# A recurrence with routed experts: projections under the tanh, products ahead of the low products, exponentials a step later, other routing groups at the end

## What was changed

Three banks hold the projections instead of two (the expert products keep one, and get two of the three when the recurrence ends), and the first four matmuls of a projection are issued after the low products, three steps ahead. The expert product moves ahead of the low products. The exponentials and the conversions of x get other places in ScalarE's order, and the conversions of the experts spread over more steps. Tables are made after steps 56 and 62 in place of 60, in fewer or other steps, and the counting on of a table is a function of its own.

```diff
-ENDS = (4, 8, 12, 16, 20, 24, 28, 32, 36, 40, 44, 48, 52, 56, 60, 64)
-TABLES = (12, 20, 28, 36, 44, 52, 60, 64)
+ENDS = (4, 8, 12, 16, 20, 24, 28, 32, 36, 40, 44, 48, 52, 56, 60, 62, 64)
+TABLES = (12, 20, 28, 36, 44, 52, 56, 62, 64)
...
+SLOW = 20
+CHOOSE = {n: r for r, n in enumerate(ENDS)}
+RANK_LATE = {n + 1: r for r, n in enumerate(ENDS) if n < SLOW}
+RANK = {n: r for r, n in enumerate(ENDS) if n >= SLOW}
+PLACE = {n + (2 if n < SLOW else 1): r for r, n in enumerate(ENDS)}
+
+
+PART_A = {12: 14, 62: 63, 64: 65}
+PART_B = {12: 15, 62: 63, 64: 65}
+PART_C = {12: 15, 62: 63, 64: 66}
+PART_D = {12: 16, 62: 63, 64: 66}
+COPY = {12: 17, 62: 64, 64: 67}
+COUNT_ON = {12: 18, 52: 56, 62: 64}
+for _n in TABLES:
+    PART_A.setdefault(_n, _n + 1)
+    PART_B.setdefault(_n, _n + 2)
+    PART_C.setdefault(_n, _n + 3)
+    PART_D.setdefault(_n, _n + 3)
+    COPY.setdefault(_n, _n + 4)
+    COUNT_ON.setdefault(_n, _n + 5)
...
+    _n = TABLES[ROUND_OF[_q]]
+    STEP.append(max(STEP[-1] + 1 if STEP else 0, _n + (10 if _n < SLOW else 9)))
...
-PART_A = {n + 2: j for j, n in enumerate(TABLES)}
-PART_B = {n + 3: j for j, n in enumerate(TABLES)}
-PART_C = {n + (5 if n < 60 else 3): j for j, n in enumerate(TABLES)}
-PART_D = {n + (6 if n < 60 else 4): j for j, n in enumerate(TABLES)}
-COPY = {n + (7 if n < 60 else 5): j for j, n in enumerate(TABLES)}
-
-CHOOSE = {n: r for r, n in enumerate(ENDS)}
-RANK = {n + 1: r for r, n in enumerate(ENDS)}
-PLACE = {n + 2: r for r, n in enumerate(ENDS)}
...
+X_HIGH = {0: 2}
+X_LOW = {1: 2}
+for _u in range(3, T // 2):
+    X_HIGH[2 * _u - 5 if _u % 2 else 2 * _u - 6] = _u
+    X_LOW[2 * _u - 4 if _u % 2 else 2 * _u - 5] = _u
 
 RB = 14
 RO = 8
 RP = 3
+XP = 3
+NA = 3
...
-        acc = [ps(f"acc{i}", [P, 512]) for i in range(2)]
+        acc = [ps(f"acc{i}", [P, 512]) for i in range(NA)]
         hTp = [ps(f"hTp{k}", [P, 512]) for k in range(KC)]
         tTp = ps("tTp", [P, 512])
-        py = [ps(f"py{i}", [P, 512]) for i in range(2)]
+        py = ps("py", [P, 512])
...
+        made, made_before = banks([py], [py, acc[(T - 1) % NA], acc[(T - 2) % NA]], T + 2)
...
-                if t % 2 == 0 and t // 2 + 2 < T // 2:
-                    x_high(t // 2 + 2)
-                if 3 <= t < 11:
-                    experts_high(t - 3)
-                if 12 <= t < 20:
-                    if t % 2 == 0:
-                        bias_high((t - 12) // 2)
-                    else:
-                        bias_row((t - 12) // 2)
+                if t in X_HIGH:
+                    x_high(X_HIGH[t])
+                if t - 1 in CHOOSE and t < T:
+                    exps(CHOOSE[t - 1])
+                if 3 <= t < 17 and t % 4 in (3, 0):
+                    experts_high((t - 3 + 1) // 2 if t % 4 == 0 else (t - 3) // 2)
+                if 2 <= t < 18 and t % 4 == 2:
+                    bias_high((t - 2) // 4)
+                if 4 <= t < 20 and t % 4 == 0:
+                    bias_row((t - 4) // 4)
                 q = TILE_AT.get(t + 1)
                 if q is not None:
                     tile_high(q)
-                if t in CHOOSE:
-                    exps(CHOOSE[t])
+                if t == T:
+                    exps(CHOOSE[T])
...
-                dve.wait_ge(e_ready, r + 1)
-                summed = link(V.reduce_sum(ex_sum[:, lo:hi], ex[:, lo:hi, :], AX.X))
                 dve.wait_ge(rank_ready, r + 1)
                 ranked = link(V.scalar_tensor_tensor(out=oh_rank[:, lo:hi, :], in0=p_rank[:, 0:n, :], scalar=float(E * CAP),
                                                      in1=oh[:, lo:hi, :], op0=ALU.add, op1=ALU.mult))
                 if ENDS[r] in TABLES:
                     count(TABLES.index(ENDS[r]))
+                dve.wait_ge(e_ready, r + 1)
+                summed = link(V.reduce_sum(ex_sum[:, lo:hi], ex[:, lo:hi, :], AX.X))
+                dve.wait_ge(v_chain, ranked)
+                added = link(V.reduce_sum(rank_of[:, lo:hi], oh_rank[:, lo:hi, :], AX.X))
+                if r + 1 < len(ENDS):
+                    V.tensor_tensor(cum[:, :], cum[:, :], oh_sum[:, :], ALU.add).then_inc(cum_ready, 1)
                 dve.wait_ge(v_chain, summed)
...
+                dve.wait_ge(v_chain, added)
...
+            def count_on(j):
+                n = FIRST[j + 1] - FIRST[j]
+                step(V.tensor_scalar(capped[:, :], tiles_upto, float(n), None, ALU.min))
+                step(V.scalar_tensor_tensor(out=newly[:, :], in0=tiles_before[:, :], scalar=float(n),
+                                            in1=capped[:, :], op0=ALU.min, op1=ALU.subtract))
+                link(V.tensor_tensor(done_plus[:, :], done_plus[:, :], newly[:, :], ALU.subtract))
+                step(V.scalar_tensor_tensor(out=tile_on[:, :], in0=newly[:, :], scalar=float(-P), in1=tile_on[:, :],
+                                            op0=ALU.mult, op1=ALU.add))
+                if j + 1 == FINAL:
+
+                    step(V.tensor_scalar(done_plus[:, :], done_plus[:, :], (P - 1.0) / P, None, ALU.subtract))
...
             x_low(1)
-            for t in range(LAST + 2):
-                q = TILE_AT.get(t - 1)
-                if q is not None:
-                    finish(q)
+            for t in range(LAST + 1):
                 if t < T:
                     h_low(t)
-                if t % 2 and (t + 3) // 2 < T // 2:
-                    x_low((t + 3) // 2)
-                if 3 <= t < 11:
-                    experts_low(t - 3)
-                if 12 <= t < 20 and t % 2 == 0:
-                    bias_low((t - 12) // 2)
+                if t in copy and t < T:
+                    table_copy(copy[t])
+                if t in X_LOW:
+                    x_low(X_LOW[t])
+                if 5 <= t < 21 and t % 4 == 1:
+                    experts_low((t - 5) // 2)
+                    experts_low((t - 5) // 2 + 1)
+                if 3 <= t < 19 and t % 4 == 3:
+                    bias_low((t - 3) // 4)
                 if t in CHOOSE:
                     choose(CHOOSE[t])
+                if t in copy and t >= T:
+                    table_copy(copy[t])
                 if t in PLACE:
                     place(PLACE[t])
-                if t in PART_A:
-                    table_a(PART_A[t])
-                if t in PART_B:
-                    table_b(PART_B[t])
-                if t in PART_C:
-                    table_c(PART_C[t])
-                if t in PART_D:
-                    table_d(PART_D[t])
-                if t in COPY:
-                    table_copy(COPY[t])
-                if COPY.get(t - 1) == FINAL:
+                if t in on and on[t] < FINAL:
+                    count_on(on[t])
+                if t in part_a:
+                    table_a(part_a[t])
+                if t in part_b:
+                    table_b(part_b[t])
+                if t in part_c:
+                    table_c(part_c[t])
+                if t in part_d:
+                    table_d(part_d[t])
+                if t == COPY[T] + 2:
                     table_skips()
                 q = TILE_AT.get(t + 1)
                 if q is not None:
                     tile_low(q)
+                q = TILE_AT.get(t)
+                if q is not None:
+                    finish(q)
...
-            def project(t):
-                a, u, cols = acc[t % 2], t // 2, slice(t % 2 * P, (t % 2 + 1) * P)
+            def project_begin(t):
+                a, u, cols = acc[t % NA], t // 2, slice(t % 2 * P, (t % 2 + 1) * P)
+                if t >= NA:
+
+                    pe.wait_ge(h_ready, t - NA + 1)
+                    if t > NA:
+                        pe.wait_ge(lg_ready, t - NA)
                 mm(a[:, 0:HW], two_ones[:, :], b_parts[:, :], start=True)
                 pe.wait_ge(xhi_ready, u)
-                for k in range(KC):
-                    mm(a[:, 0:D], x_hi[u % 2][:, k, cols], wx_hi[:, k, :])
-                    mm(a[:, 0:D], x_hi[u % 2][:, k, cols], wx_lo[:, k, :])
+                mm(a[:, 0:D], x_hi[u % XP][:, 0, cols], wx_hi[:, 0, :])
+                mm(a[:, 0:D], x_hi[u % XP][:, 0, cols], wx_lo[:, 0, :])
+                mm(a[:, 0:D], x_hi[u % XP][:, 1, cols], wx_hi[:, 1, :])
+
+            def project_end(t):
+                a, u, cols = acc[t % NA], t // 2, slice(t % 2 * P, (t % 2 + 1) * P)
+                mm(a[:, 0:D], x_hi[u % XP][:, 1, cols], wx_lo[:, 1, :])
                 pe.wait_ge(xlo_ready, u)
                 for k in range(KC):
-                    last = mm(a[:, 0:D], x_lo[u % 2][:, k, cols], wx_hi[:, k, :])
+                    last = mm(a[:, 0:D], x_lo[u % XP][:, k, cols], wx_hi[:, k, :])
                 if t % 2:
                     last.then_inc(x_done, 1)
...
             def product(q, at):
-                qp, a = q % RP, py[q % 2][:, 0:D]
+                qp, a = q % RP, made[q][:, 0:D]
                 cols = bass.ds(at, D)
-                if q >= 2:
-                    pe.wait_ge(t_o, q - 1)
+                if made_before[q] is not None:
```

(129 more changed lines are left out.)

## The program it belongs to

```python
h = tanh(h @ Wh + x[:, t] @ Wx + b)              # 64 steps, h is 128 x 256
logits = h @ router_w.T + router_b               # 8 experts
weight, e = max(softmax(logits)), argmax(logits)
out = x + weight * (h @ expert_w[e].T + expert_b[e])
```

## The kernel as it stood

| what | value |
|---|---|
| median time | 257.18 us |
| profiled execution: its time, its span | 256.27 us, 254.5 us |
| TensorE busy, 8 to 65 us / 65 to 100 / 100 to 187 | 42.94 of 57 / 32.67 of 35 / 86.45 of 87 us |
| TensorE busy and granted clock, 187 to 206.3 us | 14.45 of 19.3 us, 0.81 |
| TensorE busy and granted clock, 206.3 to 238 us | 29.89 of 31.7 us, 0.90 |
| mean record of a matmul acc<-whr_hi,hh | 284 ns |
| GpSimd scatters of rows / of results | 64 of 1014 ns / 71 of about 990 ns |

### Profiler output for the unedited kernel

The page is one execution under the profiler, slowest core; times in us unless marked ns, Lnnn a source line. Parts: engine busy times, 40 slices in busy tenths (PEclk is TensorE's granted clock), DMA queues, the critical chain, the costliest instruction groups (busy, mean ns, idle before and its releaser), DMA issues.

```text
span 254.5 us, 5872 instructions
## 1 busy us (share of the span) xinstructions
PE 213.9 (84%) x1744; PEld 202.4 (80%) x1744; DVE 167.7 (66%) x692; ACT 108.2 (43%) x395; POOL 140.8 (55%) x168
## 2 busy tenths in 40 slices
PE   7877776876899899999999999999995879799600
PEld 4776666765899799999999999999985879799500
DVE  1636665666678568777877787687867746699600
ACT  3456665655544444454445544544432112233100
POOL 8000426153366717675765767576757676677760
PEclk9999999999999999999999999999998567999965
DMA  6999796482997699789969996962695887988210
GB/s 221 415 375 384 215 325 171 174 281 100 306 323 275 209 352 345 280 273 359 329 262 287 391 356 211 354 243 108 222 365 199 280 335 253 301 257 248 92 56 0
DMA packets 31669, 66.98 MB, mean 263 GB/s; under 512 B 4241, under 2 KB 13077, under 8 KB 31510
## 3 DMA queue, kind: packets, MB, share of 16 engines
q1 hardware_dynamic: 22692, 40.52, 49.1%
q0 software_dynamic: 8528, 25.70, 26.5%
q10 hardware_dynamic: 420, 0.40, 0.4%
HBM read 38.75 MB, written 28.77 MB: 265 GB/s over the span
## 4 chain that ended last, share of the span: by engine, by line
PE 71%; DVE 10%; ACT 8%; issue 4%; DMA 2%; POOL 2%; ACTq 0%; DVEq 0%; POOLq 0%
PE acc L700 33%; PE py L700 24%; PE hTp L738 7%; PE tTp L781 4%; ACT rows L424 3%; DVE tile_out L659 2%; PE prk L700 2%; POOL out L376 2%; PE hTp L781 1%; DMA bias<-b 1%; ACT x_hi L417 1%; DMA out<-tile_out,tile_id 1%; DVE hl L526 1%; ACT hh L433 1%; DVE be_parts L539 1%
## 5 line engine op out<-in xcount | busy, mean ns | idle before, releaser
L365 POOL DMA_INDIRECT sorted_rows<-rows,slot x64 | 64.9, 1014 | 67.0 <-DVE slot L579 49.3
L376 POOL DMA_INDIRECT out<-tile_out,ring x53 | 52.7, 994 | 32.8 <-DVE tile_out L659 19.7
L659 DVE SCALAR_TENSOR_TENSOR tile_out<-py,ring 128x256 f32<-128x256 f32 x71 | 34.3, 483 | 25.3 <-PE py L700 24.4
L526 DVE TENSOR_TENSOR hl<-hTp,hh 128x128 fp32r<-128x128 f32 x128 | 31.0, 283 | 19.6 <-ACT hh L433 19.6
L433 ACT CAST hh<-hTp 128x128 fp32r<-128x128 f32 x128 | 27.8, 269 | 33.6 <-PE hTp L738 33.6
L463 ACT CAST hs_hi<-tTp 128x256 fp32r<-128x256 f32 x51 | 19.0, 373 | 52.9 <-PE tTp L781 52.9
L700 PE MATMUL py<-we_lo,hs_hi 128*128 x142 | 38.8, 292 | 0.0
L700 PE MATMUL py<-we_hi,hs_hi 128*128 x142 | 38.7, 292 | 0.0
L738 PE MATMUL hTp<-ident,rows 128*128 128x128 f32 x128 | 25.8, 283 | 14.4 <-ACT rows L424 14.4
L700 PE MATMUL acc<-whr_hi,hh 128*128 128x264 f32 (+1 forms) x128 | 33.9, 284 | 0.5 <-ACT hh L433 0.5
L700 PE MATMUL acc<-whr_lo,hh 128*128 128x264 f32 (+1 forms) x128 | 33.9, 285 | 0.0
(11 more groups left out here) (117 smaller groups left out, 473.9 us busy)
## 6 DMA issues: line engine op xcount, KB each, us to landing
ring<-sorted_rows SPq DMA_DIRECT2D x71, 264.0 KB, 5.6
rows<-x SPq DMA_DIRECT2D x16, 512.0 KB, 7.8
xg<-xT SPq DMA_DIRECT2D x15, 512.0 KB, 5.2
sorted_rows<-filler SPq DMA_DIRECT2D x8, 264.0 KB, 8.1
ring<-weT SPq DMA_DIRECT2D x1, 2048.0 KB, 11.7
sorted_rows<-rows,slot POOLq DMA_INDIRECT x64, 5.4
out<-tile_out,ring POOLq DMA_INDIRECT x53, 2.8
xg<-xT SPq DMA_DIRECT2D x1, 384.0 KB, 5.5
```

What stands on the lines that cost most here:

```text
L365: pool.indirect_dma_start(out=srt[:, :], out_offset=bass.IndirectOffsetOnAxis(ap=slot[:, t:t + 1], axis=0), in_=rows[v][:, s, :], in_offse ...
L376: pool.indirect_dma_start(out=out_rows, out_offset=bass.IndirectOffsetOnAxis(ap=index, axis=0), in_=tile_out[q % RO][:, :], in_offset=None ...
L526: V.tensor_tensor(hl[:, k, :], hTp[k][:, 0:P], hh[:, k, :].bitcast(F32), ALU.subtract).then_inc(lo_ready, 1)
L659: V.scalar_tensor_tensor(out=tile_out[q % RO][:, :], in0=py[q % 2][:, 0:D], scalar=tile_in[q % RB][:, COL_W:COL_W + 1], in1=tile_in[q % RB ...
```

## Expected

Bounds: the recurrence's chain to about 65 us, TensorE from 100 to 187 us, GpSimd's scatters at the end. Sum: 257 - 7 - 4 - 2 + 5 - 4 = 245 us, 8 in 10 between 237 and 252.

## Timing with the edit

Run time went down by 1.3%.

The changed kernel takes 253.91 us (median of four runs, 252.16 to 254.94) against 257.2 us: a ratio of 0.987, 95% interval 0.983 to 0.992. It is faster by 1.3%; 245 us was forecast, with 237 to 252 as the range.

The account below looks back on a forecast made before the run.

Parts of the forecast that it names:

- the early steps: Recurrence up to about 65 us, a chain through one step: 7 us saved over 21 steps, 4 us by later exponentials.
- the tail: From 187 us to the end: routing 62 and 64 apart and counting on later gives GpSimd work sooner, 4 us gained.
- the full stage: From 100 to 187 us, TensorE full: no work removed, 0.14 us left open in some 35 steps, 5 us lost.
- plain step: Up to about 65 us, a step without the exponential's wait: 2.49 us, about 0.47 us less after the change, 2.0 us.
- 2 us from gaps: Gaps in the stretch up to 100 us: the change was to gain another 2 us there.
- the exponential alone: Up to about 65 us: issuing the exponential later saves about 0.8 us in each of five steps, 4 us.
- The strongest way to the other side: VectorE and ScalarE hold early steps, one product bank costs 0.2 us a step from 100 us: 260 us; slower 0.05.

## Review

### Why the prediction was wrong

**The main cause.** The change gained 15 us in the early steps and in the tail and lost 12.1 us between them (and 1.1 us before step 1), because the new order of TensorE's matmuls leaves TensorE waiting in nearly every step that carries a tile. From step 22 to step 63 the recurrence took 132.9 us against 120.8. With both orders put back from step 22 on, and all else of the change kept, the kernel took 242.3 us against 253.9 for the whole change and about 257 before it, and a step from 30 to 63 took 2.96 us, as before the change (2.97), against 3.29 with it. With the product alone behind the low products again it took 245.5 us and 3.08 us a step, most of the way; with the whole projection alone behind the transposes again 265.1 us and 3.56 us a step, worse than the whole change.

**The step that failed: the price of the full stage.** The prediction said that only four matmuls would cover the tanh and the end of the last matmul, leaving 0.14 us open in some 35 steps, 5 us. That mechanism was right, its size too small, and a second one was put at nothing:

- The opening at the tanh is larger. From the last of the four matmuls to the first one behind the transposes it took 0.47 us in one step and 0.54 in the next, against 0.26 with the product back under the tanh: 0.21 to 0.28 us, not 0.14. In front of the transposes 0.16 and 0.23 us of it are open; the rest lies between the two transposes, which the sum left out (they took 0.44 us where 0.38 is unhindered). With the product alone put back a step became 0.21 us shorter (3.29 to 3.08).
- A second opening was left out. Moving four of seven projection matmuls out from behind the transposes leaves three to cover the casts of h. From the low part of x to the second matmul of the recurrence it took 0.52 us, and 0.36 with all seven back: 0.16 us in a plain step. The prediction counted these four matmuls only as a gain for the early chain. With the whole projection put back as well a step became another 0.12 us shorter (3.08 to 2.96), less than 0.16, in part because in steps with a table two small matmuls stand in this opening and fill it.

Together that is 0.33 us a step from 30 to 63 in place of 0.14; against the kernel before those 33 steps lost 10.4 us. The other 1.7 us went in steps 22 to 30, in the stretch where the prediction hoped for 2 us from gaps. In sum, 3 us of loss was forecast from step 22 to 63 and 12.1 was measured: the whole distance between 245 and 253.9 us.

**What was right.** Early, where the recurrence is a chain, the forecast was 11 us and steps 1 to 22 gave 10.0. Its parts were split otherwise: the exponential alone, moved in the kernel before, gave 2.8 us there and not 4, since only four steps were long and not five, and VectorE's low part of h then held the next step by 0.31 us; the rest, 7.2 us by difference, belongs to the projections under the tanh and the other conversions, which no run took apart. A plain step fell to 2.16 us and not to 2.0, about the 0.16 us of the second opening.

The tail gave 5.0 us for the 4 forecast, from the last tanh to the end 60.7 us against 65.8. GpSimd began 39 scatters there in place of 42: 34 of results in both, 5 of rows in place of 8. Three fewer at 1.29 us each make 3.9 us, an estimate that fits the forecast's reason, work for GpSimd sooner. In the three kernels that undo orders of the full stage the tail stayed at 60.3 to 61.1 us, while the last tanh moved by 20 us; so it goes with what these kept (routing groups, tables, banks after the recurrence, exponentials). Which of these, no run has shown; with the exponential alone a step later the tail took 64.1 us, with 42 scatters still.

**The strongest way to the other side**, 260 us by slow early steps and a loss of 0.2 us a step, named the right stage and too small a loss, but not its cause: it put the loss on the products' one bank, and with one bank and the old orders a step was as long as before (2.96 us). That the early steps gained nearly in full kept the result on the faster side.

### What to carry to other kernels

On an engine that takes its work in program order, independent work is cover for waits, and it can be spent once: list each wait of the recurrence (here about 0.7 us at the tanh, which is four matmuls at 0.12 us and the opening, and about 0.5 us at the casts, three matmuls and the opening) and the work that stands under it, before and after, for each stage. An order that shortens a chain where the engine has room can lengthen it where the engine is full; the order may be switched at the step where the stage changes, as the 242.3 us of the kernel with both orders put back from step 22 show. Judge a full TensorE by matmuls per stretch at the same granted clock, not by its busy time.

### What was not expected of the hardware

A stretch in which TensorE showed 99% busy ran 9% fewer matmuls than another at 99% (519 and 572 in 65 us, both at a granted clock of 1.00). The matmul that waited had a longer record (0.39 us at the first product with h, against 0.28 us unhindered), and the two transposes behind the tanh 0.44 us against 0.38; so pauses of 0.1 to 0.3 us appear in no idle time of the matmuls. The weight loads show the one at the tanh as idle (4.5 us in 20 waits from 100 to 187 us), but not the one at the casts. The Trainium skill, PSUM — Partial Sum Buffer, Engine vs sequencer instructions, says that matmuls start and complete in program order while weight loads may overlap running matmuls; the traces agree, in that with the product ahead and the whole projection behind the transposes none of the projection's matmuls, which need nothing of that tanh, filled the pause (0.47 us from 141.90 to 142.37 in that kernel's chain).
